# Attention probabilities turned by 32x32 block transposes on VectorE and copies between SBUF partitions, with three shared PSUM banks for the projections

**Profile.** One profiled execution on the slowest core, in us unless ns is written; L12 is line 12 of the kernel. 1 busy time (PEld: TensorE's weight loads), 2 busy tenths in 40 slices (PEclk: granted clock), 3 DMA queues, 4 the chain that ended last, 5 costly groups with the idle time before them and its releaser, 6 DMA issues.

```text
span 344.7 us, 5555 instructions; the slowest of 8 cores (325.1 to 344.7 us)
## 1 busy us (share of the span) xinstructions
PE 333.0 (97%) x2050; PEld 305.0 (88%) x2050; DVE 224.5 (65%) x459; ACT 172.0 (50%) x347; POOL 101.2 (29%) x94
## 2 busy tenths in 40 slices
PE   6699999999999999999999999999999999999995
PEld 5588999999999899999999999999999999998895
DVE  4845656566565665656657676767676767688774
ACT  2345456464564435534445545464555546475462
POOL 3642602020330205942089406960411020000200
PEclk9698888888888888888889999999999999999999
DMA  6962211001030001020010210031000000000001
GB/s 168 300 226 63 62 32 31 2 0 30 2 91 2 30 0 33 1 61 32 0 32 0 63 30 32 1 62 32 30 2 0 2 1 3 0 2 1 2 0 61
DMA packets 8218, 13.13 MB, mean 38 GB/s; under 512 B 704, under 2 KB 3584, under 8 KB 8192
## 3 DMA queue, kind: packets, MB, share of 16 engines
q1 hardware_dynamic: 8192, 12.78, 13.2%
HBM read 12.26 MB, written 0.52 MB: 37 GB/s over the span
## 4 chain that ended last, share of the span: by engine, by line
PE 91%; DVE 4%; DMA 2%; ACT 1%; issue 1%; POOL 1%; SPq 1%; DVEq 0%; POOLq 0%; ACTq 0%
PE scores L667 38%; PE pj_bank L667 20%; PE z_bank L756 17%; PE turned L734 11%; PE scores L789 3%; DMA x_all<-xk 2%; PE turned L799 2%; DVE normed L591 1%; DVE stream L631 1%; DVE stats L580 1%; POOL rstd L457 0%; ACT probs L518 0%; DVE probsT_lo L562 0%; PE scores L688 0%; SPq L372 0%
## 5 line engine op out<-in xcount | busy, mean ns | idle before, releaser
L610 DVE CUSTOM_DVE_ANT_0 scores<-scores,hidden_keys 128x256 f32<-128x256 f32 (+1 forms) x64 | 53.3, 833 | 36.4 <-PE scores L667 36.3
L525 ACT ACTIVATE probsT_hi<-turned 128x512 fp32r<-128x512 f32 (+2 forms) x81 | 46.3, 573 | 49.2 <-PE turned L734 49.0
L562 DVE TENSOR_TENSOR probsT_lo<-turned,probsT_hi 128x512 fp32r<-128x512 f32 (+2 forms) x81 | 52.9, 655 | 14.2 <-ACT probsT_hi L525 13.0
L518 ACT ACTIVATE probs<-scores,neg_max 128x256 f32<-128x256 f32 (+1 forms) x64 | 50.7, 793 | 3.7 <-DVE neg_max L610 3.6
L734 PE MATMUL turned<-ident,probs 128*128 128x128 f32 x320 | 49.5, 289 | 0.0
L756 PE MATMUL z_bank<-probsT_hi,v_hi 128*128 128x256 f32 (+7 forms) x128 | 42.2, 330 | 0.0
L756 PE MATMUL z_bank<-probsT_hi,v_lo 128*128 128x256 f32 (+7 forms) x128 | 41.6, 325 | 0.0
L756 PE MATMUL z_bank<-probsT_lo,v_hi 128*128 128x256 f32 (+7 forms) x128 | 41.6, 325 | 0.0
L512 ACT ACTIVATE v_hi<-pj_bank 128x512 fp32r<-128x512 f32 x32 | 19.2, 599 | 44.5 <-PE pj_bank L667 44.5
L734 PEld LDWEIGHTS turned<-ident,probs 128*128 128x128 f32 x320 | 39.0, 147 | 2.3
L667 PE MATMUL scores<-xT_hi,w_qk_hi 128*128 128x512 f32 x96 | 40.2, 419 | 0.3 <-ACT probs L518 0.3
(11 more groups left out here) (110 smaller groups left out, 706.9 us busy)
## 6 DMA issues: line engine op xcount, KB each, us to landing
raw_qkv<-wqkv SPq DMA_DIRECT2D x24, 256.0 KB, 3.0
raw_o<-wo SPq DMA_DIRECT2D x8, 256.0 KB, 3.0
raw_ff<-w SPq DMA_DIRECT2D x2, 704.0 KB, 10.5
x_all<-xk SPq DMA_DIRECT2D x4, 256.0 KB, 5.0
raw_ff<-w SPq DMA_DIRECT2D x1, 640.0 KB, 11.6
stream<-xq SPq DMA_DIRECT2D x1, 512.0 KB, 9.3
out<-stream SPq DMA_DIRECT2D x2, 256.0 KB, 2.4
hidden_keys<-mask SPq DMA_DIRECT2D x1, 128.0 KB, 8.7
```

What stands on the lines that cost most here:

```text
L518: sc.activation(probs[h % 2][:, PROBS_AT[i]:PROBS_AT[i + 1]], scores[i % 2][:, 0:keys_of(i)], ACT.Exp, bias=neg_max[:, h, i:i + 1], scale= ...
L525: sc.activation(probsT["hi"][:, n % PT_RING, cols], turned[n % 2][:, cols], ACT.Copy).then_inc(t_hi, 1)
L562: ve.tensor_tensor(dst, src, hi.bitcast(f32), ALU.subtract).then_inc(done, 1)
L610: ve.tensor_tensor_reduce(out=tile, in0=tile, in1=hidden_keys[:, S - keys_of(i):], scale=1.0, scalar=LARGEST, op0=ALU.add, op1=ALU.min, ac ...
```

**Starting point.**

| | before |
|---|---|
| measured time, median of two runs | 346.32 us (346.22 to 346.42) |
| the profiled execution's own time; its span on the slowest core | 346.49 us; 344.7 us |
| spans of the cores | 325.1 and 325.4 us (cores 0, 1), 344.3 to 344.7 us (the other six) |
| mean granted TensorE clock, core 3 | 0.904 |
| TensorE busy | 333.0 us, 97% |
| TensorE weight load busy | 305.0 us, 88% |
| VectorE busy | 224.5 us, 65% |
| ScalarE busy | 172.0 us, 50% |
| GpSimd busy | 101.2 us, 29% |
| chain that ended last | TensorE 91%, VectorE 4%, DMA 2% |
| of it TensorE writing the transposes | 11% |

**Computes.**

```python
x = x + attention(layernorm(x), W_K, W_Q, W_V, W_O)    # x: (4, 1024, 256), 16 heads of 128
x = x + ffn(layernorm(x), w1, w2, w3)

def attention(x, W_K, W_Q, W_V, W_O):
    k, q, v = (einsum('ihd,bpd->biph', W, x) for W in (W_K, W_Q, W_V))
    scores = einsum('biph,biqh->biqp', k, q)
    mask = tril(ones((1024, 1024)))
    masked = scores * mask - 1e10 * (1 - mask)
    attn = softmax(masked / sqrt(128), axis=-1)
    z = einsum('biqp,biph->biqh', attn, v)
    return einsum('df,bqf->bqd', W_O, z_flat)          # z_flat: the heads side by side

def ffn(x, w1, w2, w3):                                # hidden width 704, each w rounded to -1, 0, 1
    hidden = sigmoid(x @ quantize(w1).T) * (x @ quantize(w2).T)
    return hidden @ quantize(w3).T
```

**Change tried.** Heads 0 to 14 no longer use TensorE to turn the probabilities. ScalarE writes the exponentials in cells of 32 columns, grouped by the quarter of the key block. VectorE transposes each 32x32 block in place (step TR, one instruction for each query tile, 2560 columns for a head). SyncE then starts 16 copies for each head, which move 32 partitions by 2560 bytes each, from one quarter of the partitions to another, into one SBUF tile `turned`; this tile takes the memory of two tiles that are used only at the start and end. ScalarE copies the high part out of it in four steps (PH), and GpSimd subtracts for the low part in four steps. The copies of a head wait until GpSimd has finished with `turned` for the head before. The high parts of weights move from GpSimd to ScalarE (step W), and the quantising of the feed-forward weights is cut into nine pieces on GpSimd. The last head still uses the transposes of TensorE. The two PSUM banks of the transposes and the bank of the projections become a ring of three banks for all of V, QK, O and the last head's T; QK no longer uses the banks of the scores. The order of the steps on every engine changes: a head's AV now comes after the next head's S and the QK of the head after that.

```diff
+PJ_RING = 3
+BLK = 32
+NB = P // BLK
+CELLS = QT * (QT + 1)
+ROW = CELLS * BLK
...
 PE_HEAD = [
-    ("S", 1, 0), ("T", 0, 0), ("T", 0, 1), ("V", 1, 0), ("S", 1, 1), ("T", 0, 2), ("AV", 0, 0), ("AV", 0, 1), ("S", 1, 2),
-    ("T", 0, 3), ("O", -1, 0), ("AV", 0, 2), ("T", 0, 4), ("S", 1, 3), ("V", 1, 1), ("QK", 2, 0), ("QK", 2, 1), ("O", -1, 1),
-    ("AV", 0, 3), ("AV", 0, 4), ("QK", 2, 2),
+    ("S", 0, 0), ("S", 0, 1), ("O", -2, 0), ("S", 0, 2), ("O", -2, 1), ("S", 0, 3), ("V", 0, 0), ("QK", 1, 0), ("QK", 1, 1),
+    ("QK", 1, 2), ("AV", -1, 0), ("AV", -1, 1), ("AV", -1, 2), ("AV", -1, 3), ("V", 0, 1),
 ]
...
 ACT_HEAD = [
-    ("T", 0, 0), ("S", 1, 0), ("T", 0, 1), ("V", 1, 0), ("T", 0, 2), ("S", 1, 1), ("T", 0, 3), ("S", 1, 2), ("T", 0, 4),
-    ("V", 1, 1), ("S", 1, 3), ("QK", 2, 0), ("QK", 2, 1), ("AE", 0, 0), ("QK", 2, 2),
+    ("S", 0, 0), ("S", 0, 1), ("PH", -1, 0), ("S", 0, 2), ("PH", -1, 1), ("PH", -1, 2), ("S", 0, 3), ("PH", -1, 3), ("V", 0, 0),
+    ("QK", 1, 0), ("QK", 1, 1), ("QK", 1, 2), ("W", 0, 4), ("W", 0, 5), ("AE", -1, 0), ("V", 0, 1),
 ]
...
 DVE_HEAD = [
-    ("T", 0, 0), ("T", 0, 1), ("S", 1, 1), ("V", 1, 0), ("T", 0, 2), ("S", 1, 2), ("O", -1, 0), ("T", 0, 3), ("T", 0, 4),
-    ("S", 1, 3), ("V", 1, 1), ("R", 1, 0), ("QK", 2, 0), ("O", -1, 1), ("QK", 2, 1), ("AE", 0, 0), ("S", 2, 0), ("QK", 2, 2),
+    ("S", 0, 0), ("S", 0, 1), ("TR", 0, 0), ("O", -2, 0), ("S", 0, 2), ("TR", 0, 1), ("O", -2, 1), ("S", 0, 3), ("TR", 0, 2),
+    ("V", 0, 0), ("TR", 0, 3), ("R", 0, 0), ("QK", 1, 0), ("QK", 1, 1), ("QK", 1, 2), ("AE", -1, 0), ("V", 0, 1),
 ]
...
+def cell(r):
+
+    return r * (r + 1)
+
+
+def cells(r):
+
+    return SHARE * (r + 1)
+
+
+def tile_of(n):
+
+    return QT - 1 - n
...
+        arena = sb("arena", [P, 2 * KB * D])
+        x_all = arena[:, 0:KB * D].rearrange("p (n d) -> p n d", d=D)
+        normed = arena[:, KB * D:2 * KB * D].rearrange("p (n d) -> p n d", d=D)
+        turned = arena[:, 0:NB * ROW]
...
-        probsT = {n: sb(f"probsT_{n}", [P, PT_RING, Q], f32r) for n in HL}
+        probsT = {n: sb(f"probsT_{n}", [P, KB, Q], f32r) for n in HL}
...
-        turned = [pb(f"turned{i}", [P, CW]) for i in range(2)]
+        pj_ring = [pb(f"pj{i}", [P, CW]) for i in range(PJ_RING)]
         z_bank = pb("z_bank", [P, CW])
-        pj_bank = pb("pj_bank", [P, CW])
...
+        def pj_bank(kind, h, i):
+            return pj_ring[PJ_AT[kind, h, i] % PJ_RING]
+
+        def pj_ready(eng, s, kind, h, i):
+            eng.wait_ge(s, PJ_AT[kind, h, i] + 1)
+
+        def pj_free(eng, kind, h, i):
+            wait(eng, pj_out, PJ_AT[kind, h, i] - PJ_RING + 1)
...
+        def cells_of(t, r):
+
+            return t.rearrange("p (s e w) -> p e s w", s=NB, w=BLK)[:, cell(r):cell(r) + cells(r), :, :]
+
+        def by_cell(keys):
+            return keys.rearrange("p (k s w) -> p k s w", s=NB, w=BLK)
+
+        def turned_probs(n, r):
+
+            return probsT[n][:, 0:cells(r), r * P:(r + 1) * P].rearrange("p k (s w) -> p k s w", w=BLK)
...
+            for t in range(LAST):
+                sp.wait_ge(tr_done, s_at(t, QT))
+                wait(sp, pl_done, QT * t)
+                if t == 0:
+                    sp.wait_ge(ln_turned, XN)
+                for a in range(NB):
+                    for c in range(NB):
+                        sp.dma_start(turned[c * BLK:(c + 1) * BLK, a * ROW:(a + 1) * ROW],
+                                     probs[t % 2][a * BLK:(a + 1) * BLK, c * ROW:(c + 1) * ROW]).then_inc(moved, 16)
+                for part, g in W_FIRST[-1:] * (t == 0) + [w_step(t, i) for i in range(2)]:
+                    if g + 1 < NG:
+
+                        sp.wait_ge(w_split, W_AT[part, g] + 1)
+                        load_w(part, g + 1)
...
+            def turned_lo(h, n):
+
+                r = tile_of(n)
+                hold(ph_done, s_at(h, n) + 1)
+                gp.tensor_tensor(turned_probs("lo", r), cells_of(turned, r), turned_probs("hi", r).bitcast(f32),
+                                 ALU.subtract).then_inc(pl_done, 1)
...
+            for t in range(H):
+                for n in range(QT * (t > 0)):
+                    turned_lo(t - 1, n)
+                if t == 1:
+                    hold(ff_abs, 1)
+                    for i in range(DT):
+                        gp.memset(raw_ff[:, i * FP + F:(i + 1) * FP], 0.0).then_inc(ff_pad, 1)
+                if t < LAST:
+                    for i in range(2):
+                        if w_step(t, i) in W_AT:
+                            split(w_step(t, i))
+                if t in QUANT_SLOT:
+                    quantise(*QUANT_SLOT[t])
...
+                        sc.activation(cells_of(probs[h % 2][:, :], i), by_cell(src), ACT.Exp,
+                                      bias=neg_max[:, h, i:i + 1], scale=-1.0, accum_out=row).then_inc(s_exp, 1)
+                elif kind == "PH":
+                    r = tile_of(i)
                     if i == 0:
-
-                        wait(act, t_done, t_at(h - 1, 0))
-                    act.wait_ge(s_max, s_at(h, i) + 1)
-                    sc.activation(probs[h % 2][:, PROBS_AT[i]:PROBS_AT[i + 1]], scores[i % 2][:, 0:keys_of(i)], ACT.Exp,
-                                  bias=neg_max[:, h, i:i + 1], scale=-1.0, accum_out=row_sum[:, h, i:i + 1]).then_inc(s_exp, 1)
+                        act.wait_ge(moved, 16 * NB * NB * (h + 1))
+                        if h > 0:
+
+                            act.wait_ge(av_done, AV_AT["AV", h - 1, QT - 1] + 1)
+                    sc.activation(turned_probs("hi", r), cells_of(turned, r), ACT.Copy).then_inc(ph_done, 1)
...
+                elif kind == "TR":
+                    dve.wait_ge(s_exp, s_at(h, i) + 1)
+                    own = probs[h % 2][:, :].rearrange("p (s c) -> p s c", s=NB)[:, :, cell(i) * BLK:(cell(i) + cells(i)) * BLK]
+                    ve.transpose(own, own).then_inc(tr_done, 1)
...
-                    for kb, r0, r1, at in turns_of(h)[i]:
+                    for kb, r0, r1, at in TURNS_LAST[i]:
                         for r in range(r0, r1):
                             src = PROBS_AT[r] + kb * P
-                            last = te.transpose(turned[n % 2][:, at + (r - r0) * P:at + (r - r0 + 1) * P],
+                            last = te.transpose(pj_bank(kind, h, i)[:, at + (r - r0) * P:at + (r - r0 + 1) * P],
                                                 probs[h % 2][:, src:src + P], ident[:, :])
-                    last.then_inc(t_done, 1)
-                elif kind == "AV":
-                    n, turns = t_at(h, i), turns_of(h)[i]
-                    u = 1 if h == LAST and i >= LAST_FIRST else 0
-                    first, final = (i == 0 or (h, i) == (LAST, LAST_FIRST)), n + 1 == turns_until(h, u)
-                    if first:
-
-                        if (h, u) == (LAST, 0):
-                            pe.wait_ge(s_exp, s_at(LAST, 2) + 1)
-                        else:
-                            wait(pe, z_lo, h)
-                    if h % HG == 0:
-                        pe.wait_ge(pj_out, PJ_AT["V", h // HG, max(kb for kb, _, _, _ in turns) // 2] + 1)
-                    pe.wait_ge(t_lo, n + 1)
+                    last.then_inc(pj_done, 1)
...
+                elif kind == "AV":
+                    r = tile_of(i)
+                    if i == 0 and h > 0:
+
+                        pe.wait_ge(z_lo, Z_AT["AE", h - 1, 0] + 1)
+                    if h % HG == 0:
+                        pj_ready(pe, pj_out, "V", h // HG, r)
+                    pe.wait_ge(pl_done, s_at(h, i) + 1)
+                    head = slice((h % HG) * DH, (h % HG + 1) * DH)
+                    for kb in (2 * r + 1, 2 * r):
+                        for m, p in (("hi", "hi"), ("lo", "hi"), ("hi", "lo")):
+                            last = te.matmul(z_bank[:, kb * OWN:Q], v[(h // HG) % 2, m][:, kb, head], probsT[p][:, kb, kb * OWN:Q],
+                                             start=kb == KB - 1 and (m, p) == ("hi", "hi"), stop=kb == 0 and p == "lo",
+                                             skip_group_check=True)
                     last.then_inc(av_done, 1)
...
```

More of the change, by code:

```diff
@@ L44 @@
 LAST = H - 1
-HI_ON_ACT = 2
 WARM_UP = 10
@@ L133, with turned_columns, v_step, w_step @@
 LAST_FIRST = 2
-def turns_of(h):
-    return TURNS_LAST if h == LAST else TURNS
 def skipped(kb, r0):
     return max(0, kb * OWN - r0 * P)
-def turned_columns(h, n):
-    (kb0, r0, _, _), (_, a, z, at) = turns_of(h)[n][0], turns_of(h)[n][-1]
+def turned_columns(n):
+    (kb0, r0, _, _), (_, a, z, at) = TURNS_LAST[n][0], TURNS_LAST[n][-1]
     return slice(skipped(kb0, r0), at + (z - a) * P)
-def all_steps(before, half, after, extra):
+def cell(r):
[4 more added lines that the diff above has]
+    return QT - 1 - n
+def v_step(t, i):
+    return ((t + 1) // HG, i) if t % HG else (t // HG, HG + i)
+def w_step(t, i):
+    if t % HG == 0:
+        return ("qk_0", t // HG + 1) if i == 0 else ("o", t // HG)
```

(130 more changed lines are left out.)

244 lines of the change are left out of this document (106 added, 138 removed), and 42 rows, old and new, of tables (ACT_AFTER, ACT_BEFORE, DVE_AFTER, DVE_BEFORE).

**After the run.** The kernel now needs 8.6% more time.

The changed kernel took 376.96 us (median of 11 runs, 372.96 to 378.66) and the kernel before 346.52 us (median of 10 runs on the same chip). The ratio is 1.086, with a 95% interval of 1.080 to 1.093: 8.6% slower, where 328 us had been predicted.

A forecast was written before the change was run, and what follows sets the result against it. TensorE was taken to bound the heads, with the new copy loop as long or slightly longer; at 17.9 us per head, 14 x 1.1 us saves about 15 us, plus some 3 us from heads 0 and 14: 328 us, range 308 to 350.

The forecast's parts named there:

- TensorE bounds the heads before: Heads of the kernel before: TensorE busy throughout, about 20 us a head at clock 0.81 and 17.6 us at 1.00.
- Taking the transposes away frees 2.0 to 2.4 us a head: TensorE in each head: 20 transposes removed at 0.12 us each, leaving TensorE alone 15.6 to 17.7 us per head.
- VectorE's exchange is even: VectorE in the heads: subtractions of 655 ns are exchanged for transposes of about as many columns, taken as even.
- Issuing the 16 copies takes 5 to 7.5 us: SyncE in each head: a DMA issue takes about 0.47 us, perhaps quicker for 32 rows, so 16 take 5 to 7.5 us.
- the round of copies: New loop over the tile `turned`: issue, landing, first high part and GpSimd in sequence, 16 to 18 us per head.
- landing: End of the copies in each head: the last one lands about 3 us after the issuing.
- the first high part: Loop over `turned`, after landing: the first copy of the high part takes about 1.2 us, an estimate.
- A head was put at 17.9 us: The 14 steady heads: 17.9 us each after the change, 1.1 us saved per head, about 15 us in all.
- The round closes only through GpSimd and the shared tile: Loop over `turned`: the next head's copies may start only after GpSimd's 6.5 us for 2560 columns.
- The pessimistic case: Loop at 0.47 us per issue, GpSimd slowed by half: 21.4 us, kernel near 380 us; slower by over 2% given 0.17.
- The ends of the kernel: Heads 0 and 14: some 3 us more saved, beyond the steady heads.

**Why the prediction was wrong.**

**TensorE bounds the heads before: right.** It was busy for the whole of two stretches of 22 us, one at a clock of 0.81 and one at 1.00, and the chain that ended last had it at 91%.

**Taking the transposes away frees 2.0 to 2.4 us a head: right for TensorE, but nothing of it reaches the end.** With the copies left out of the changed kernel a head takes 17.0 us, where the kernel before takes 17.7 us at the same full clock. Only 0.7 us remains of the 2.0 us: TensorE waits 0.85 us a head for an exponential of ScalarE, and its weight load about 0.5 us for a PSUM bank of the ring. And the two ends of the kernel lose more than these 0.7 us a head bring.

**VectorE's exchange is even: right.** The block transposes of a head take 0.45, 0.71, 0.98 and 1.24 us, 3.4 us in all, about what the subtractions of a head took; VectorE's busy time fell from 224.5 to 217.6 us. "VectorE: DVE Perf Modes" of the Trainium skill says under "The three transpose paths" that this transpose turns 32x32 blocks only and does not make a whole 128x128 transpose. The runs agree: where the blocks stayed in their quarters of the partitions, the output was another one. This exchange between quarters is what the 16 copies are for.

**Issuing the 16 copies takes 5 to 7.5 us: the step that failed.** It took the 0.47 us of an HBM load of 128 partitions as an upper end and hoped that 32 partitions would be quicker. A copy costs SyncE 0.63 us, 16 cost 10.0 to 11.2 us. The other terms of the round of copies were close: landing 2.1 us (3 said), the first high part 1.06 us (1.2 said), GpSimd 6.1 us for 2560 columns (6.5 said). With the measured issue the same sum is 19.3 to 20.5 us instead of 16 to 18, and the rounds in the trace took 19.0 to 21.3 us, 19.8 us on average. A head was put at 17.9 us and took 19.9 us. Over 13 heads this is 26 us of the 49 us by which the time was missed; nearly all of the rest lies in the two ends, told below.

**This is the main cause of the slower kernel.** With the same bytes in 4 issues of 128 partitions instead of 16 of 32, each quarter copied onto itself, the kernel took 338.6 us instead of 376.7 us on the same chip; with 16 issues and half of the bytes it took 375.4 us. So it is the number of copies issued one after the other, not what they carry, and it costs 38 us. The four copies and no copies at all (338.4 us) are alike. No run has the exchange between quarters and few issues: the only one that kept the whole computation, with half of the copies issued by ScalarE's queue, took 371.5 us, and in it ScalarE stood still for up to 5 us a head while its queue issued. "Perfetto Trace Analysis" of the Trainium skill names, under "What "DMA-bound" means", the issuing engine's sequencer as one of the limits, seen as a track of solid DMA slices while it makes descriptors. The trace agrees as to the solid slices, with 34% of the chain on SyncE's queue while the DMA engines were 36% busy; what SyncE does in them no run here shows.

**The round closes only through GpSimd and the shared tile: wrong in part.** ScalarE's list has the first high part ahead of the next exponentials and of V's high part. So the late copies also hold up the very block transposes that the next copies wait for, and TensorE's PSUM bank. With GpSimd's subtractions halved the kernel still took 372.5 us, a gain of 4.2 us in all, not of 3 us a head. A second buffer for the tile was not tried; this run suggests that alone it would bring little.

**The pessimistic case had the time (380 us) but not the reason.** It took 0.47 us an issue and a GpSimd slowed by half, 21.4 us a round. GpSimd was not slowed: a subtraction of 512 columns took 1.29 us, as before. The missing time lay in the issue, a round took 19.8 us, and the rest of the slowdown lay in the ends of the kernel, which that case left out. That its total is close is luck.

**What the prediction did not price at all: waits of TensorE, and its clock after them.** In heads 2 to 14 TensorE waited up to 4.1 us for a PSUM bank that ScalarE's late steps held up. After a wait of 3.2 us its granted clock was 0.50 for 8 us, and that head took 24.4 us. The kernel before had no such wait in its heads: its longest was 0.4 us.

**The ends of the kernel: some 3 us were forecast as gained there, and 18.6 us were lost.** In the two profiled kernels the part up to head 2 got 3.6 us longer and the part behind the start of head 15 got 15.0 us longer; the low clock of the kernel before hides some of the loss. Between cores of like clock the start is 8.0 us longer, heads 2 to 14 are 26.4 us longer and the tail is 13.8 us longer. In the new order head 14's values come after those of head 15, so the output projections, the normalisation and the first feed-forward products follow one another with little for TensorE to do between. In the version with four copies, putting head 14's values first brought the kernel from 338.6 to 330.5 us. That is 8.1 of the 11.5 us by which it stood above the kernel before. What is left is a balance: 8.1 us gained in heads 2 to 14, against a start that is 7.3 us longer and a tail that is 4.3 us longer. The longer start is not made by the copies, as it is the same without them; TensorE waits 2.6 us there for the low part of head 0's probabilities. The rest of it was not taken apart.

**How much was lost depends on the kernel before.** On the first chip that kernel ran at a granted clock of about 0.90 on six of its cores and took 346.5 us; on the second it took 327.1 us. The changed kernel took 377 us on both. It is 8.6% slower on the one and 15.2% on the other: in the same 160 us of its heads TensorE did 801 matmuls at a clock of 0.82 and 806 at 0.97, because the issue of the copies, which sets the pace, has no part in TensorE's clock.

**What to carry to other kernels.**

Count the DMA instructions of a round before their bytes: at 0.63 us each in one queue, 16 small copies are 10 us, and a copy of 128 partitions costs the issuer no more than one of 32. On an engine that also computes they stop its work for as long as they take to issue: 5 us for 8 copies on ScalarE. If a round has to have them, two ways that were not tried here are to spread them over time, so that each starts as soon as its part is ready, and to give them to an engine with little else in its list. When work leaves the busiest engine, put the new latency into the lists of all other engines, and look at the tail of the kernel separately, since a step that arrives one head later lengthens it: here by 8 us. And compare parts of two kernels only between cores with the same granted clock.

**What the runs showed of the hardware.**

The time of an issue did not follow its size. Sixteen copies in a row took 10.0 to 11.2 us with 2560 bytes in each of 32 partitions (0.63 to 0.70 us each) and 10.0 to 11.4 us with 1280 bytes; four in a row with 2560 bytes in each of 128 partitions took 2.4 to 2.6 us, 0.60 to 0.65 us each. It did depend on what the queue had just done: an HBM load of 128 partitions (256 KB) that was issued alone took 0.33 us, and right behind the 16 copies 0.58 us. What makes the difference, and why some rows of 16 took 1 us longer, stays open.

Two queues issued at the same time and hardly slowed each other: 8 copies on SyncE's queue took 4.96 to 5.1 us in nine of 15 heads beside 8 on ScalarE's queue, and up to 6.4 us in the others; the median issue was 0.59 us on the one and 0.62 us on the other.

GpSimd subtracted 512 columns scattered in cells of 32 in 1.29 us, and 512 columns side by side in 1.28 us.
